# Gated linear attention with a mixture of experts: the carried state held as 128x32, its products on small array tiles, and another order within a chunk

**Trace summary.** The page is one execution under the profiler, slowest core; times in us unless marked ns, Lnnn a source line. Parts: engine busy times, 40 slices in busy tenths (PEclk is TensorE's granted clock), DMA queues, the critical chain, the costliest instruction groups (busy, mean ns, idle before and its releaser), DMA issues.

```text
span 355.9 us, 14243 instructions
## 1 busy us (share of the span) xinstructions
PE 319.4 (90%) x5230; PEld 265.1 (74%) x5230; DVE 267.2 (75%) x581; ACT 219.7 (62%) x474; POOL 244.2 (69%) x292
## 2 busy tenths in 40 slices
PE   0699997799899999999899999999999988999960
PEld 0699665466666767677678999999799977999950
DVE  4993580699979998897727999988787774777730
ACT  1445987466565664555645777566677774777740
POOL 6352082589999999999839999910287673777773
PEclk9999999999999999999989999999999998999996
DMA  8689078223444311221170111112154452455332
GB/s 225 235 291 271 1 178 211 70 70 109 132 112 111 102 48 56 65 73 53 50 237 25 47 29 30 29 44 60 48 71 62 61 68 33 65 72 63 37 31 22
DMA packets 47257, 32.01 MB, mean 90 GB/s; under 512 B 12502, under 2 KB 44886, under 8 KB 46902
## 3 DMA queue, kind: packets, MB, share of 16 engines
q1 hardware_dynamic: 39270, 23.07, 24.3%
q0 software_dynamic: 7504, 7.95, 13.0%
q10 hardware_dynamic: 432, 0.28, 0.3%
HBM read 18.10 MB, written 13.19 MB: 88 GB/s over the span
## 4 chain that ended last, share of the span: by engine, by line
PE 76%; POOL 5%; issue 3%; DMA 3%; ACT 3%; DVE 1%; SPq 1%; POOLq 1%; ACTq 0%; DVEq 0%
PE PS L1043 73%; POOL out L591 3%; DMA dR<-lbc_scr 2%; POOL small L576 2%; PE PS L1087 1%; PE PS L1228 1%; DMA lbc_scr<-C 1%; DMA elb_scr<-C 1%; POOLq L127 1%; POOL rows L579 0%; ACT Z L612 0%; DVE F L990 0%; ACT L714 0%; ACT L648 0%; POOL x_sb L582 0%
## 5 line engine op out<-in xcount | busy, mean ns | idle before, releaser
L591 POOL DMA_INDIRECT out<-F,ids x44 | 68.2, 1551 | 49.8 <-DVE ids L980 35.0
L1043 PE MATMUL PS<-C 64*32 64x64 f32 (+3 forms) x2816 | 82.6, 265 | 5.4 <-issue 3.0
L1043 PEld LDWEIGHTS PS<-C 64*32 64x32 f32 (+3 forms) x2816 | 56.9, 118 | 29.1 <-issue 15.0
L990 DVE TENSOR_TENSOR F<-F,PS 128x512 f32<-128x512 f32 x76 | 51.5, 685 | 29.5 <-PE PS L1043 22.2
L1043 PE MATMUL PS<-C,W 128*128 128x256 f16 (+1 forms) x534 | 64.0, 277 | 3.3 <-DVE C L984 2.3
L742 ACT ACTIVATE F<-PS 128x512 f32<-128x512 f32 x76 | 45.4, 597 | 33.2 <-PE PS L1043 32.1
L1043 PEld LDWEIGHTS PS<-C,W 128*128 (+1 forms) x534 | 52.9, 100 | 11.3 <-issue 4.4
L996 DVE TENSOR_TENSOR F<-F 128x512 f16<-128x512 f32 x76 | 52.8, 706 | 4.4 <-ACT F L747 1.7
L747 ACT ACTIVATE F<-F 128x512 f16<-128x512 f32 x76 | 47.1, 628 | 13.7 <-DVE F L990 13.7
L687 ACT ACTIVATE C<-PS 128x512 f32<-128x512 f32 x64 | 38.2, 597 | 24.7 <-PE PS L1043 23.0
L1043 PE MATMUL PS<-xh,W 128*128 (+1 forms) x256 | 45.7, 277 | 0.7 <-ACT rows L718 0.4
(11 more groups left out here) (135 smaller groups left out, 540.7 us busy)
## 6 DMA issues: line engine op xcount, KB each, us to landing
F<-w SPq DMA_DIRECT2D x8, 512.0 KB, 5.6
xsort<-C POOLq DMA_DIRECT2D x1, 2860.0 KB, 9.0
C<-xsort SPq DMA_DIRECT2D x22, 130.0 KB
x_sb<-x SPq DMA_DIRECT2D x8, 256.0 KB, 5.7
k_scr<-C SPq DMA_DIRECT2D x8, 256.0 KB, 3.8
C<-k_scr SPq DMA_DIRECT2D x32, 64.0 KB, 2.4
out<-x_sb SPq DMA_DIRECT2D x16, 128.0 KB, 1.8
C<-elb_scr SPq DMA_DIRECT2D x30, 64.0 KB, 2.2
```

The source lines that it names most:

```text
L591: pool.indirect_dma_start(out, bass.IndirectOffsetOnAxis(ap=ids[:, k:k + 1], axis=0), ysb[:, n % 2, t, :], None, compute_op=ALU.add).then_ ...
L990: dve.tensor_tensor(silu[:, half, :], silu[:, half, :], PS[:, 3 + 4 * half, :], ALU.mult).then_inc(S["f_h"], 1)
L1043: return pe.matmul(out_, lhsT, rhs, start=start, stop=stop)
```

**Starting point.**

| | before |
|---|---|
| median of 3 runs | 355.19 us (354.0 to 357.82) |
| time of the profiled execution | 357.82 us |
| its span, and mean granted TensorE clock | 355.9 us, 0.981 |
| TensorE busy in the span | 319.4 us (90%) |
| VectorE, ScalarE, GpSimd busy in the span | 267.2, 219.7, 244.2 us |
| busy in the 25 us from 100 to 125: TensorE, VectorE, ScalarE, GpSimd | 23.84, 23.68, 15.58, 23.74 us |
| busy in the 25 us from 150 to 175: TensorE, VectorE, ScalarE, GpSimd | 24.99, 20.96, 13.65, 23.50 us |

**Task.**

```python
def step(S, inputs):
    qb, kb, vb, lb = inputs            
    o_inter = jnp.einsum('bhid,bhde->bhie', qb * jnp.exp(lb)[..., None], S)
    A = jnp.einsum('bhid,bhjd->bhij', qb, kb)
    diff = jnp.where(mask, lb[..., :, None] - lb[..., None, :], -jnp.inf)
    A = A * jnp.exp(diff)
    o_intra = jnp.einsum('bhij,bhjd->bhid', A, vb)
    tot = lb[..., -1]
    kd = kb * jnp.exp(tot[..., None, None] - lb[..., None])
    S_new = jnp.exp(tot)[..., None, None] * S + jnp.einsum('bhjd,bhje->bhde', kd, vb)
    return (S_new, o_inter + o_intra)
```

**Change tried.** The state and its masked update shrink from 128x128 to 128x32 (row: head and key feature; column: head within its group of four, and value feature). The state's update is made by eight products of 64x32 with 32 columns instead of two with 128, and its part of the output by eight products on 32 rows instead of two on 128; the mask is `hsel`, which the queries' spreading uses already, and `hmask` goes. The order changes within a chunk: TensorE makes the second half's exponents ahead of the update, makes the sum of squares after the waits for the state, and the next chunk's first exponents ahead of the attention products; ScalarE takes the first half's exponentials ahead of the eviction; VectorE takes the first scores ahead of the mask, and the second after the first state update. GpSimd's operations are unchanged.

```diff
--- before.py
+++ after.py
@@ -59,7 +59,7 @@
 
 COLS = {}
 _at = 0
-for _name, _n in [("ident", P), ("hmask", H), ("hsel", HQ),
+for _name, _n in [("ident", P), ("hsel", HQ),
                   ("rank", P), ("ones", P), ("cum", P), ("suffix", P), ("expand", P), ("grow", P), ("cmask", CG),
                   ("scan0", R * NCH), ("one7", R), ("order", R), ("fill", NCH), ("blk", NBLK)]:
     COLS[_name] = (_at, _at + _n)
@@ -96,7 +96,6 @@
     put("order", (R - np.arange(R))[None])
     put("fill", (BW * np.arange(NCH))[None])
     put("blk", np.arange(NBLK)[None])
-    put("hmask", head_of(k) == np.arange(H)[None])
     put("hsel", head_of(k) % HQ == np.arange(HQ)[None])
     return c
 
@@ -275,8 +274,8 @@
         xrow = C.take([P, 2, BT, ROW])
         xsh = C.take([P, 2, BW], F16)
         xsl = C.take([P, 2, BW], F16)
-        state = C.take([P, 2, NS, D])
-        um = C.take([P, 2, NS, D])
+        state = C.take([P, 2, NS, QR])
+        um = C.take([P, 2, NS, QR])
 
         def v_of(rows_, b):
 
@@ -686,13 +685,13 @@
                         wait(act, S["dve_p"], 2 * n + half - 1)
                         act.activation(ebuf[:, half, :], PS[:, 0, :], ACT.Exp).then_inc(S["act_e"], 1)
 
+                    if has(0):
+                        decays(0)
                     if has(2):
                         act.wait_ge(S["pe_av"], n - 1)
                         wait(act, S["pe_w"], n - 3)
                         act.activation(oT[:, b, :].rearrange("p (s i) -> p s i", s=NS), PS[:, 5:7, 0:SUB], ACT.Copy
                                        ).then_inc(S["act_ot"], 1)
-                    if has(0):
-                        decays(0)
                     if known and n == 0:
                         act.wait_ge(S["grow_ps"], 1)
                         act.activation(elb_now.rearrange("p b t -> p (b t)"), PS[:, 7, 0:2 * P], ACT.Exp
@@ -944,23 +943,23 @@
 
                     if has(0):
                         low_w(n)
-                        dve.wait_ge(S["pe_u"], n + 1)
-                        wait(dve, S["dve_s0"], n - 1)
-                        dve.tensor_tensor(um[:, b].rearrange("p s (h e) -> p s h e", e=HD),
-                                          PS[:, 5:7, P:2 * P].rearrange("p s (h e) -> p s h e", e=HD),
-                                          cc("hmask").unsqueeze(1).unsqueeze(3).broadcast_to([P, NS, H, HD]),
-                                          ALU.mult).then_inc(S["dve_um"], 1)
                         if n == 0:
                             for v in range(4):
                                 dve.wait_ge(S[f"k_out{v}"], 16 * (NGRP // 4))
                         scores(0)
-                        scores(1)
+                        dve.wait_ge(S["pe_u"], n + 1)
+                        wait(dve, S["dve_s0"], n - 1)
+                        dve.tensor_tensor(um[:, b].rearrange("p s (k e) -> p s k e", e=HD),
+                                          PS[:, 5:5 + NS, P:P + QR].rearrange("p s (k e) -> p s k e", e=HD),
+                                          cc("hsel").unsqueeze(1).unsqueeze(3).broadcast_to([P, NS, HQ, HD]),
+                                          ALU.mult).then_inc(S["dve_um"], 1)
                         if n == 0:
                             dve.wait_ge(S["dec"], 1)
                         dve.wait_ge(S["dve_um"], n + 1)
                         wait(dve, S["pe_i"], n - 1)
                         dve.scalar_tensor_tensor(state[:, b, 1, :], state[:, b, 0, :], dec[:, bass.ds(c * NS, 1)],
                                                  um[:, b, 0, :], ALU.mult, ALU.add).then_inc(S["dve_s1"], 1)
+                        scores(1)
                         if n == 0:
                             late_values(NEARLY + 1)
                     if has(1):
@@ -1172,15 +1171,18 @@
                         last.then_inc(S["grow_ps"], 1)
                         by_tokens(NEARLY, late_bank(NEARLY), 2).then_inc(S["late_piece"], 1)
                         pe.wait_ge(S["late_v"], 1)
+
                     pe.wait_ge(S["pool_kd"], n + 1)
                     pe.wait_ge(S["pool_v"], n + 1)
                     wait(pe, S["act_ot"], n - 1)
-                    for s in range(NS):
-                        tok = slice(s * SUB, (s + 1) * SUB)
-                        last = mm(PS[:, 5 + s, P:2 * P].rearrange("p (q h e) -> p q h e", q=HQ, h=HQ),
-                                  kd[tok, b, :], v_of(tok, b))
+                    exponents(1)
+                    for q in range(HQ):
+                        rq = slice(q * QR, (q + 1) * QR)
+                        for s in range(NS):
+                            tok = slice(s * SUB, (s + 1) * SUB)
+                            last = mm(PS[rq, 5 + s, P:P + QR].rearrange("p (k e) -> p k e", e=HD),
+                                      kd[tok, b, rq], v_of(tok, b)[:, q])
                     last.then_inc(S["pe_u"], 1)
-                    exponents(1)
                     if known and n == 0:
                         pe.wait_ge(S["elb_first"], 1)
                         by_tokens(NEARLY + 1, late_bank(NEARLY + 1), 2).then_inc(S["late_piece"], 1)
@@ -1190,8 +1192,6 @@
                     pe.wait_ge(S["act_ot"], n - 1)
                     wait(pe, S["act_attn"], n - 2)
                     mm(PS[:, 7, 0:D], oT[:, b, :], wo_sb[:]).then_inc(S["pe_w"], 1)
-                    pe.wait_ge(S["act_sq"], n - 1)
-                    mm(PS[:, 7, D:D + 1], squares[:, b, :], one).then_inc(S["pe_ss"], 1)
                 if has(1):
 
                     wait(pe, S["act_ot"], n - 1)
@@ -1199,11 +1199,21 @@
                     pe.wait_ge(S["dve_s1"], n)
                     wait(pe, S["dve_s0"], n - 2)
                     pe.wait_ge(S["pool_qd"], n)
-                    pe.wait_ge(S["dve_p"], 2 * n)
+                if has(2):
+                    pe.wait_ge(S["act_sq"], n - 1)
+                    mm(PS[:, 7, D:D + 1], squares[:, b, :], one).then_inc(S["pe_ss"], 1)
+                if has(1):
                     for s in range(NS):
                         tok = slice(s * SUB, (s + 1) * SUB)
-                        last = mm(PS[:, 5 + s, 0:SUB], state[:, u, s, :], q_dec[:, u, tok], True, False)
+                        for q in range(HQ):
+                            rq = slice(q * QR, (q + 1) * QR)
+                            last = mm(PS[rq, 5 + s, 0:SUB], state[rq, u, s, :], q_dec[rq, u, tok], True, False)
                     last.then_inc(S["pe_i"], 1)
+                if has(-1):
+                    exponents(0, ahead=1)
+                if has(1):
+                    if known and n >= NCH - 1:
+                        pe.wait_ge(S["pe_i"], n)
                     for k in range(HQ):
                         for q in range(HQ):
                             h = HQ * q + k
@@ -1213,8 +1223,6 @@
                                           vblk[tok, u, q, k * QR:(k + 1) * QR],
                                           pbuf[tok, u, h * SUB:(h + 1) * SUB], False, k == HQ - 1)
                     last.then_inc(S["pe_av"], 1)
-                if has(-1):
-                    exponents(0, ahead=1)
 
             def attend(i):
                 for b in range(2):
```

**After the run.** Run time went up by 8.8%.

| | before | after |
|---|---|---|
| median | 355.66 us (353.89 to 360.69, 12 runs) | 387.8 us (385.15 to 392.84, 12 runs) |
| ratio to before | | 1.0884, 95% interval 1.0836 to 1.0932 |
| span of the profiled execution | 355.9 us | 384.4 us |
| mean granted TensorE clock | 0.981 | 0.925 |
| code loads of the instruction queue q8 | 35 | 48 |

The ratio leaves out executions in the chip's slower state, some per cent longer, so it is not quite that of the two medians. The kernel is 32 us slower by the medians. The two profiled executions are 28.5 us apart, and the chunk loop holds all of it: from the first score product of the first chunk to that of the last, the trace has 114.5 us before and 143.6 us after.

The account below looks back on a forecast made before the run. GpSimd was taken to bound the chunk loop at 3.34 us a quiet chunk. 355.2 - 3 (shorter updates) - 3 (scatter freed) + 3 (keys and copy), with some 0.5 us lost to first chunks, gave about 352.7; predicted 353 us, range 347 to 360.

Parts of the forecast that it names:

- GpSimd sets the pace, and TensorE's chain stays close to 3.4 us a chunk: Chunk loop: GpSimd's five operations take 3.34 us a quiet chunk; TensorE's scores, mask, state and attention chain remains near 3.4 us.
- sixteen small products cost no more than four large ones: TensorE in the chunk loop: eight plus eight small state products are no cheaper in all than two plus two large ones.
- Shorter state updates give GpSimd time back: Chunk loop: shorter VectorE updates give back about 0.07 us each of grown queries and decayed keys; 0.1 us kept, 3 us over 32 chunks.
- the weight splits that moved beside it: Splits of 895 ns move toward query spread and decayed keys: scatter freed 3 us, keys and copy lengthened about 3 us.
- The new order costs nothing on TensorE's chain: Chunk loop: the chain of first scores, mask, state's product and attention products remains close to 3.4 us.
- The way to the slower side: Every split holds decayed keys or copy 0.5 us in 18 chunks, TensorE's chain adds 0.05 us, less 3 us: near 361 us.
- The chance of 0.22 for slower: Whole kernel: 0.22 for slower, against 0.36 for faster by over 1% and 0.42 for within 1%.

**Why the prediction was wrong.**

**The main cause is the length of TensorE's loop body in instructions.** The change replaces four large products of a chunk by sixteen small ones. That takes the loop's body of eight chunks from 1,604 to 1,995 instruction records. Before, in the one pass that repeats the body, the instruction queue loaded no code from 119 to 151 us. After, a block of code was loaded every 3 to 6 us through the whole loop, this pass included, 48 loads in all against 35. TensorE stood still where no semaphore holds it: 1.44 us in the middle of a chunk's score products, and 3.6 us behind the branch with which the body begins again. With the body cut from eight chunks to four, and nothing else touched, the kernel took 367.4 us instead of 387.8 us, and loads fell to 28. With the small tiles in the old order the same cut took it from 384.0 to 360.1 us. So 20 us or more of the 32 hang on the body's length. The cut also leaves less code that is passed only once, ahead of the loop and behind it, and part of the stalls lay in such code; what the repeated loading costs by itself was not measured.

The Trainium skill, "Runtime: NRT & Kernel Launch", section "Instruction fetch mechanics", gives TensorE room for 2,048 instructions, filled in blocks of 256, and says that a taken branch to code outside the window stops the engine until it is fetched. In the changed kernel the stall of 3.6 us at the loop's return agrees, and so do the 20 loads saved with the shorter body. In the kernel before, the same branch went back over 1,604 records with no load and only 0.6 us to the next weights, which a purely sequential prefetch, as the section has it, would not give. A body of 1,995 records was loaded anew. These are records of the trace, and where between the two the limit lies no run here shows.

**Part of that loss came through the clock.** TensorE's granted clock from 100 to 200 us had a mean of 0.81, that is 38 us of the 100 at 1.2 GHz and the rest at 2.4 GHz; in the changed kernel with the body of four chunks it was 1.00 from 100 to 185 us. Both falls in these 100 us came after such gaps: the one at 118 us after a gap of 1.44 us that ended at 115.6, the one at 173 us after gaps of 1.19 and 1.64 us that ended at 166.0 and 171.4. From 175.88 to 181.01 us, at the low clock and without a large gap, a chunk took 5.13 us between two of GpSimd's copies of the values, and from 156.50 to 160.18, at the high clock, 3.68 us. By these two, 38 us hold 7.4 slow chunks of 1.4 us more each, about 10 us: an estimate, and about half of the 20 us.

**GpSimd sets the pace, and TensorE's chain stays close to 3.4 us a chunk:** the first half was true of before, and the second is the step that failed. It was argued that sixteen small products cost no more than four large ones. Their durations bear that out: with the body of four chunks the sixteen were busy 0.7 us a chunk from 100 to 150 us, the four large ones before 1.1 us. But their number was put at no cost, and it lengthened the loop's body. GpSimd then waited 30.7 us for TensorE ahead of the value copy (75 to 200 us), against 0.3 us before, and from 100 to 150 us it made nine scatters instead of fourteen.

**Shorter state updates give GpSimd time back:** right in mechanism. Grown queries went from 521 to 446 ns, the decayed keys from 474 to 412 ns, the scatter from 1187 to 1022 ns, and the copy of the values rose, from 327 to 464 ns, as foreseen for the weight splits that moved beside it. This is worth 0.1 to 0.2 us a chunk to an engine that was no longer the slowest. One reading was a little off: 50 us over 14 chunks gave 3.57 us a chunk, while from start to start of the query spreads it was 3.65 us. It changes nothing in the outcome.

**The new order costs nothing on TensorE's chain:** wrong, by 7 to 10 us with the small tiles and a body of four chunks, where the new order took 367.4 us and the old 360.1 us. With the state kept large and only the order changed the kernel took 371.9 us, 17 us over before; with the small tiles and the body of eight chunks the order added only 4 us (387.8 against 384.0). So the parts do not add up, and why the price differs was not taken apart. The largest part found is on VectorE: the first state update was put where GpSimd's query spread starts. With the body of four chunks it lasted 1319 ns on average for 128x32 elements, longer than the 644 ns that 128x128 took before in its old place; the second update of a chunk, of the same shape, lasted 241 ns. From 100 to 150 us each of these first updates ended 0.06 us after a spread did. The second scores (VectorE's product of scores and decays for the chunk's second half) stood behind it, and the next chunk's score products waited 3.6 us in these 50 us for them. With the second scores ahead of the update again the kernel took 362.8 us instead of 367.4. With the next chunk's first exponents alone moved back it took 368.8 us, no gain. What else of the order costs time, some 3 to 4 us, stays open; so do the 4 to 5 us by which the small tiles in the old order with the body of four chunks stay above before.

The Trainium skill, "SBUF — State Buffer", section "Who interferes with whom", has VectorE instructions with two SBUF inputs contend with GpSimd instructions that read SBUF, by a lock in which the later one waits. The trace agrees that one is held until the other is done: an update of 1.12 us ended 0.06 us after a spread of 1.05 us. Which was the later one it does not bear out: that update is recorded 0.01 us ahead of the spread, and another, of 1.57 us, 0.45 us ahead of it, and in both cases the spread took its usual 1.05 us.

**The way to the slower side** was put as weight splits holding the keys or the copy by 0.5 us each, near 361 us, itself past the range's end of 360. The size was right where a split ran beside the copy from its start: such copies took 0.81 to 0.83 us, and 0.29 us alone. That is the small part; neither code loads nor clock nor the held update were in it. The chance of 0.22 for slower therefore rested on another mechanism than the one that came.

**What to carry to other kernels.**

When an operation is split into many small ones inside a hardware loop, count the instructions of the body on that engine as well as their time: look in the page at the loads of the instruction queue, and in the timeline for gaps named "issue" inside a group that has no wait. Where a loop's body is unrolled only for convenience, a shorter body is a cheap thing to try; here it was worth 20 us with no other edit. And an operation that shrinks still has to be placed: on VectorE a small one that starts beside a long GpSimd operation can last as long as that one (here 1.12 us beside a spread of 1.05 us, against 0.24 us for the same shape elsewhere), and holds all that is queued behind it.

**What the runs showed that was not expected.**

A loop body of 1,604 TensorE instruction records was repeated with no code load for 32 us, while one of 1,995 loaded a block every 4 to 5 us in its repeated pass. Nothing between the two was measured. The same small-tile kernel took 24 us more with the body of eight chunks than with that of four. Beside the stalls the granted clock was lower: in the profiled execution of the kernel with the small tiles in the old order the clock's mean was 0.952 over the span, in the changed one 0.925, against 0.981 before and 0.973 and 0.978 for the same two kernels with the body of four chunks.
